# The end of a second attention: reciprocals ahead of an addition, a last output projection in three banks, statistics beside it

## Chip, cores and metric

The kernel runs as one program on the 8 cores of a Trainium2 chip. Each pair of cores takes one of 4 batch elements; the cores don't exchange data. The metric is the device time of the slowest core in microseconds, lower is better.

## The reference, cut to what matters

A small model of two layers on 709 tokens of 256 values (1 class token, 196 image patches, 512 text tokens): embedding, attention, feed-forward, attention, feed-forward. The change lies in the last addition of the second attention and at the entry of the second feed-forward:

```python
h = h + _L1_attn_ref(_layernorm(h), Wq, bq, Wk, bk, Wv, bv, Wc, bc)   # 16 heads of 64
h = h + _L1_ffn_ref(_layernorm(h), norm1_w, w1, act_scale, act_bias, norm2_w, w2)
# inside the attention; softmax over axis 2, the queries:
attn = softmax(scores + mask, axis=2)
heads = einsum('bhqk,bhkd->bhqd', attn, v)
return heads @ Wc + bc
```

`_layernorm` subtracts the mean of a token's 256 values and divides by the root of their variance plus a small constant. The scores matrix has its keys on the partitions, so the softmax's sum runs along the free dimension, and its reciprocal scales rows of v.

## The kernel before, in words

The program is a row of stages, each a block of its own: embedding, projections, the first attention's heads and output, first feed-forward (`stage_ffn0`), second attention (`stage_attn1`), second feed-forward (`stage_ffn1`). A block ends on all engines before the next begins. From the second attention on, each core owns 355 of its element's tokens, kept in `k.hown` as three tiles of 128 tokens x 256 (`OWN_TILES` = 3).

`stage_attn1` works through 8 pairs of heads. For each pair there are scores for six tiles of keys (S0 to S5), the maxima on VectorE (L2106), exponentials on ScalarE with the sum as a second output (L2059), reciprocals of the sums, v times these reciprocals on GpSimd, the products with v on TensorE (V0 to V5), a copy of the result to `hT` on ScalarE, and the output projection (W) that TensorE writes to `psP` and VectorE adds to `k.hown` (L2151). Every engine runs its own loop over one list of steps; a step of one pair stands between steps of another. For the last pair the list is `LAST_ORDER`. There the reciprocals come tile by tile (L0 to L5 in the list: `dve.reciprocal` on L2146, GpSimd's product on L2037 in place of the whole v, TensorE's `last_pv` on L2251 into `psL`), the copy stands on L2076, and three projections are left: W of pair 5, W+ of pair 6, W++ of pair 7. `out` (L2267) makes each projection as three tiles side by side in `psP`, with one signal at the end; VectorE adds all 768 columns in one instruction.

`stage_ffn(k, True)` then begins with L1501 on VectorE, the statistics of the three tiles (`norm_stats`, L683 and L686) and on ScalarE the root of the variances (L1701), in front of which stands the load of the root's table, as the exponentials used another. `norm_terms` takes the reciprocal of that root (L1509) and normalizes the first tile; everything else of the stage hangs on it. Its end is the down projection (L1813) and the last addition (L1619), stored at once.

Of the kernel before, what the change touches and what calls it, by code (L numbers as in the profile page):

```python
# [13 lines left out]
P = 128  # L14
# [14 lines left out]
D = 256  # L29
# [649 lines left out]
def norm_stats(dve, h, tiles, st6, mv, s_st, s_bn, known=None):  # L679

    todo = tiles if known is None else known
    for t in range(todo):
        dve.bn_stats(st6[:, t, :], h[:, t, :]).then_inc(s_bn, 1)  # L683
    dve.wait_ge(s_bn, todo)
    for t in range(tiles):
        dve.bn_aggr(mv[:, t, :], st6[:, t, :]).then_inc(s_st, 1)  # L686
# [747 lines left out]
def stage_ffn(k, second):  # L1434
# [6 lines left out]
    with ExitStack() as ctx:  # L1441
# [43 lines left out]
        with nc.Block() as block:  # L1485
# [13 lines left out]
            def _(dve):  # L1499
# [16 lines left out]
                        dve.wait_ge(s_r2, 1)  # L1516
                        dve.tensor_tensor(ss[:, ts], ss[:, ts], mv[:, ts, 1], ALU.mult).then_inc(s_ss, 1)

                if second:
                    norm_stats(dve, h, TL, st6, mv, s_st, s_bn)  # L1520
                norm_terms()

                def tokens(b):
# [127 lines left out]
            def _(act):  # L1651
# [45 lines left out]
                        act.activation(hT[:, s, HALVES[half]], ps_[:, 0:512], ACT.Copy).then_inc(s_hT, 1)  # L1697

                if second:
                    act.wait_ge(s_st, TL)  # L1700
                    act.activation(sd[:, 0:TL], mv[:, 0:TL, 1], ACT.Sqrt, bias=k.epsc[:, 0:1]).then_inc(s_sd, 1)  # L1701
                else:

                    act.activation(uc[:, 3:4], k.epsc[:, 0:1], func)
# [171 lines left out]
LAST_ORDER = "S0 u V0 S1 V1 V2 S2 S3 W L0 V3 V4 V5 L1 S4 L2 L3 S5 W+ L4 L5 W++".split()  # L1876


def period_steps(it):

    if it in (0, PAIRS - 1):
        return FIRST_ORDER if it == 0 else LAST_ORDER
    return [what for what in ORDER if what != "v" or it < PAIRS - 2]


# [30 lines left out]
def stage_attn1(k, heads):  # L1916
# [4 lines left out]
    with ExitStack() as ctx:  # L1921
# [33 lines left out]
        s_q, s_k, s_v, s_qo, s_ko, s_vo = sem("q_made"), sem("k_made"), sem("v_made"), sem("q_out"), sem("k_out"), sem("v_out")  # L1955
        s_S, s_max, s_exp, s_rcp, s_vp = sem("scores"), sem("maxima"), sem("exps"), sem("recips"), sem("vp_ready")
        s_pv, s_hT, s_W, s_h = sem("pv"), sem("hT_ready"), sem("out_projected"), sem("h_added")

        def has(it, what):

# [3 lines left out]
        def of_out(it, what):  # L1964
            return it - 2 + what.count("+")

        def steps():
            for it in range(-1, PAIRS):
                for what in period_steps(it):
                    if has(it, what):  # L1970
                        yield it, what

# [6 lines left out]
        with nc.Block() as block:  # L1979
# [60 lines left out]
            @block.scalar  # L2040
            def _(act):
                for t in range(TILES):
                    act.wait_ge(s_tr, t + 1)
                    act.activation(xT[:, :, t * P:(t + 1) * P],
                                   psS[:, t % 4 * BANK:t % 4 * BANK + D].rearrange("p (c n) -> p c n", c=DC), ACT.Copy).then_inc(s_xT, 1)
                act.wait_ge(s_init, 4)
                for it, what in steps():
                    s = it % 2
                    if what[0] == "S":
                        j = int(what[1])  # L2050
                        rows, w = K_ROWS[j], WIDTH[j]
                        for hh in range(2):
                            u = 2 * j + hh
                            act.wait_ge(s_max, 12 * it + u + 1)
                            if j == 0 and hh == 0 and it >= 2:
                                act.wait_ge(s_pv, it - 1)
                            if j > 0:
                                act.wait_ge(s_exp, 12 * it + u - 1)
                            act.activation(e[0:rows, s, hh, E_AT[j]:E_AT[j] + w], masked[0:rows, u % 4, 0:w], ACT.Exp,  # L2059
                                           bias=negm[0:rows, s, u:u + 1], scale=-1.0, accum_out=sums[0:rows, s, u:u + 1]).then_inc(s_exp, 1)  # L2060
                    elif what == "k":

                        m = it + 1
                        act.wait_ge(s_k, m + 1)

                        made = psP[:, made_at:made_at + T] if m else psS[:, 2 * BANK + made_at:2 * BANK + made_at + T]
                        act.activation(kk[:, 1 - s, :], made, ACT.Identity, bias=bk[:, m:m + 1]).then_inc(s_ko, 1)  # L2067
                    elif what == "V5":
                        act.wait_ge(s_pv, it)
                        if it >= 3:  # L2070
                            act.wait_ge(s_W, it - 2)
                        act.activation(hT[:, 1 - s, 0:OWN_T], psO[:, 0:OWN_T], ACT.Copy).then_inc(s_hT, 1)
                    elif what == "L5":
                        act.wait_ge(s_pvl, 1)
                        act.wait_ge(s_W, it - 1)
                        act.activation(hT[:, s, 0:OWN_T], psL[:, 0:OWN_T], ACT.Copy).then_inc(s_hT, 1)  # L2076

            @block.vector
            def _(dve):
# [11 lines left out]
                dve.tensor_copy(k.hown[:, :, :], psS[:, 0:OWN_TILES * D].rearrange("p (c n) -> p c n", n=D)).then_inc(s_own, 1)  # L2091
                dve.wait_ge(s_init, 4)
                dve.wait_ge(s_mask, sum(len(parts) for parts in MASKS))
                for it, what in steps():
                    s = it % 2
                    o = 1 - s
                    m = it + 1
# [10 lines left out]
                    elif what == "q":  # L2108

                        dve.wait_ge(s_q, m + 1)  # L2110
                        full = (NT - 1) * OWN
                        out = q[:, o, 0:2 * OWN_T].rearrange("p (two n) -> p two n", two=2)
                        dve.tensor_scalar(out[:, :, 0:full].rearrange("p two (c n) -> p two c n", n=OWN),
                                          psP[:, made_at:made_at + 2 * full].rearrange("p (c two n) -> p two c n", two=2, n=OWN),
                                          bq[:, m:m + 1], DK ** -0.5, ALU.add, ALU.mult)
                        dve.tensor_scalar(out[:, :, full:OWN_T], psP[:, made_at + 2 * full:made_at + 2 * OWN_T].rearrange("p (two n) -> p two n", two=2),
                                          bq[:, m:m + 1], DK ** -0.5, ALU.add, ALU.mult).then_inc(s_qo, 1)
                    elif what == "k":
                        dve.wait_ge(s_qo, m + 1)
                        upper_part(dve, q_parts[0][:, o, :], q[:, o, :]).then_inc(s_qu, 1)  # L2120
                        if m == 0:

                            dve.wait_ge(s_qu, 1)
                            rest_part(dve, q_parts[1][:, o, :], q[:, o, :], q_parts[0][:, o, :]).then_inc(s_qr, 1)
                    elif what == "K":
                        dve.wait_ge(s_ko, m + 1)
                        upper_part(dve, k_parts[0][:, o, :], kk[:, o, 0:SPLIT_KEYS]).then_inc(s_ku, 1)
                    elif what in ("v", "u"):
                        if what == "u":
                            m = it  # L2130
                        dve.wait_ge(s_v, m + 1)
                        if m >= 2:
                            dve.wait_ge(s_vp, m - 1)
                        dve.tensor_tensor(v[:, m % 2, :, :], psP[:, 0:TP].rearrange("p (c n) -> p c n", n=P),
                                          bv[:, m * P:(m + 1) * P].unsqueeze(1).to_broadcast([P, NT, P]), ALU.add).then_inc(s_vo, 1)
                    elif what == "R":
                        dve.wait_ge(s_exp, 12 * it + 12)
                        if it >= 2:
                            dve.wait_ge(s_vp, it - 1)
                        dve.reciprocal(rs[:, s, :], sums[:, s, :]).then_inc(s_rcp, 1)  # L2140
                    elif what[0] == "L":
                        j = int(what[1])
                        dve.wait_ge(s_exp, 12 * it + 2 * j + 2)
                        if j == 0:
                            dve.wait_ge(s_vp, it - 1)
                        dve.reciprocal(rs[:, s, 2 * j:2 * j + 2], sums[:, s, 2 * j:2 * j + 2]).then_inc(s_rcl, 1)  # L2146
                    elif what[0] == "W":
                        p = of_out(it, what)
                        dve.wait_ge(s_W, p + 1)
                        dve.wait_ge(s_h, p + 1)  # L2150
                        dve.tensor_tensor(k.hown[:, :, :], k.hown[:, :, :], psP[:, 0:OWN_TILES * D].rearrange("p (c n) -> p c n", n=D), ALU.add).then_inc(s_h, 1)  # L2151

            @block.tensor
            def _(pe):
# [101 lines left out]
                def out(it, p):  # L2256
# [10 lines left out]
                        last = pe.matmul(psP[:, c * D:(c + 1) * D], hT[:, p % 2, c * P:(c + 1) * P], wc[:, p, :], start=True, stop=True)  # L2267
                    last.then_inc(s_W, 1)

                for it, what in steps():  # L2270
                    s = it % 2
                    if what[0] == "S":
                        scores(it, s, int(what[1]))
                    elif what in ("q", "k", "v", "u"):
                        project(it, 1 - s, what)
                    elif what[0] == "V":
                        pv(it, 1 - s, int(what[1]))
                    elif what[0] == "L":
                        last_pv(s, int(what[1]))
                    elif what[0] == "W":  # L2280
                        out(it, of_out(it, what))

# [62 lines left out]
```

## Time and profile before

| | |
|---|---|
| time, median of 2 runs | 501.91 us (501.38 to 502.43) |
| profiled execution, slowest core | 501.1 us |
| span of its slowest core (5) | 499.4 us |
| spans of the 8 cores | 488.9 to 499.4 us |
| busy on core 5: PE, DVE, ACT, POOL | 78%, 68%, 57%, 36% |

The span runs from the first to the last instruction of a core; the time also has what lies around it. PE is TensorE, DVE is VectorE, ACT is ScalarE, POOL is GpSimd. The busy shares are averages over stages of quite different kinds and say little about a place of some 10 us; that place has to be read in the timeline. A row's duration can overlap the next row of the same engine a little, and TensorE's ends are modelled.

### The profile page before, as it was taken

Reading aid. Unit: us, or ns where it says so; the run is one execution under the profiler, and the core shown is the slowest. Engines: PE = TensorE matmul, PEld = TensorE weight load, DVE = VectorE, ACT = ScalarE, POOL = GpSimd, SP = SyncE. Lnnn points to the kernel's source line nnn. Section 1 sums busy time; section 2 is a strip of 40 time slices with the busy share of each in tenths; the row PEclk is TensorE's granted clock in tenths of the full one; section 3 lists DMA queues with packets and bytes.
Section 4 is the critical chain, followed back from the end, with each engine's and each line's share of the span. In section 5 each row is a group of like instructions: output and inputs, shape, how many; then the busy total and the mean of one; then the engine's idle time right before and its main releaser. Section 6 shows DMA issues by size and latency. Waiting matters only on the chain. (4 is left out here: it accounts for less than half of the span.)

```text
span 499.4 us, 8984 instructions; the slowest of 8 cores (488.9 to 499.4 us)
## 1 busy us (share of the span) xinstructions
PE 389.7 (78%) x3071; PEld 242.8 (49%) x3071; DVE 341.0 (68%) x1134; ACT 287.0 (57%) x567; POOL 181.2 (36%) x312
## 2 busy tenths in 40 slices
PE   0497397878888998998867577499999999996235
PEld 0366254444444444444344234487777777664013
DVE  3365687799968978977223888866656665761793
ACT  1244593388858777777511668426565566552464
POOL 7000208657457477412340144423433343311100
PEclk9975599599999999999978789799999999998656
DMA  8891046366675125168103300100000000000001
GB/s 172 210 293 30 0 88 151 51 92 99 87 56 80 32 51 80 30 147 190 13 0 118 127 0 2 53 1 1 1 2 1 2 2 0 1 2 0 0 1 33
DMA packets 94192, 28.72 MB, mean 58 GB/s; under 512 B 82163, under 2 KB 91786, under 8 KB 94146
## 3 DMA queue, kind: packets, MB, share of 16 engines
q1 hardware_dynamic: 92874, 26.65, 26.1%
q10 hardware_dynamic: 1272, 1.48, 1.5%
q8 instruction: 25, 0.41, 0.3%
q14 instruction: 21, 0.17, 0.1%
HBM read 17.76 MB, written 3.48 MB: 43 GB/s over the span
## 5 line engine op out<-in xcount | busy, mean ns | idle before, releaser
L1061 ACT ACTIVATE heads_e<-heads_psB 128x512 f32<-128x512 f32 (+3 forms) x160 | 86.1, 561 | 31.5 <-PE heads_psB L1229 30.1
L2059 ACT ACTIVATE attn_e<-attn_masked_scores,attn_negm 128x709 f32<-128x709 f32 (+5 forms) x96 | 58.5, 611 | 50.4 <-DVE attn_negm L2106 50.4
L1229 PE MATMUL heads_psB<-heads_qkT 98*128 98x197 bf16 (+2 forms) x320 | 56.2, 265 | 11.8 <-ACT heads_e L1061 9.8
L2106 DVE CUSTOM_DVE_ANT_0 attn_masked_scores<-attn_psS,attn_mask 128x709 f32<-128x709 f32 (+5 forms) x96 | 49.3, 560 | 23.6 <-PE attn_psS L2193 13.9
L1118 DVE CUSTOM_DVE_ANT_0 heads_masked<-heads_psA,raw_mask 128x454 bf16<-128x454 f32 (+3 forms) x128 | 50.3, 424 | 16.7 <-PE heads_psA L1218 16.3
L1218 PE MATMUL heads_psA<-heads_qkT 96*128 96x454 bf16 (+6 forms) x256 | 56.3, 304 | 3.7 <-DMA heads_qkT<-raw_stack 1.7
L1246 PE MATMUL heads_psO<-heads_e,heads_v 128*32 128x197 f32 (+5 forms) x640 | 50.1, 370 | 1.5 <-ACT heads_oT L1041 1.5
L1113 DVE TENSOR_REDUCE heads_mpart<-heads_psA 128x1 f32<-128x512 f32 x64 | 41.5, 652 | 4.1 <-PE heads_psA L1218 3.9
L1229 PEld LDWEIGHTS heads_psB<-heads_qkT 98*128 98x128 bf16 x320 | 26.1, 98 | 34.3 <-ACT heads_qkT L1034 17.4
L1007 POOL TENSOR_SCALAR_AFFINE_SELECT heads_e<-heads_e 128x512 f32<-128x512 f32 (+1 forms) x48 | 27.3, 607 | 35.3 <-ACT heads_e L1061 35.3
L1218 PEld LDWEIGHTS heads_psA<-heads_qkT 96*128 96x128 bf16 (+1 forms) x256 | 19.8, 103 | 33.1 <-DVE heads_mpart L1113 12.1
L1857 POOL TENSOR_TENSOR attn_q_rest<-raw_raw,attn_q_upper 128x710 fp32r<-128x710 f32 x7 | 11.8, 1692 | 39.0 <-DVE attn_q_upper L1852 39.0
L1034 ACT ACTIVATE heads_qkT<-heads_psM 2x710 bf16<-2x710 bf16 x32 | 24.1, 754 | 2.8 <-PE heads_psM L1197 1.9
L1118 DVE CUSTOM_DVE_ANT_0 heads_masked<-heads_psA,raw_mask,heads_mpart 128x128 bf16<-128x128 f32 x64 | 24.4, 381 | 0.0
L1246 PEld LDWEIGHTS heads_psO<-heads_e,heads_v 128*32 128x32 f32 x640 | 16.9, 108 | 15.1 <-issue 11.8
L2229 PE MATMUL attn_psP<-all_wv,raw_raw 128*128 128x128 f32 x192 | 23.5, 279 | 0.2 <-DVE all_h_own L2151 0.2
L2229 PEld LDWEIGHTS attn_psP<-all_wv,raw_raw 128*128 128x128 f32 x192 | 22.1, 192 | 2.8 <-ACT raw_raw L2067 2.2
L2193 PE MATMUL attn_psS<-raw_raw 64*128 64x454 f32 (+3 forms) x128 | 20.3, 413 | 1.7 <-DVE attn_negm L2106 1.7
L993 POOL TENSOR_TENSOR all_att<-heads_w 128x128 f32<-128x128 f32 (+1 forms) x16 | 6.2, 388 | 39.2 <-DVE heads_w L1149 39.2
L2241 PE MATMUL attn_psO<-attn_e,attn_vp 128*64 128x355 f32 (+5 forms) x168 | 18.7, 342 | 0.0
L2059 ACT ACTIVATION_READ_ACCUMULATOR attn_e<-attn_masked_scores,attn_negm 128x1 f32 (+1 forms) x96 | 17.9, 186 | 0.0
L572 PE MATMUL embed_ps_tab<-all_identf,embed_emb 28*128 28x28 f32 x2 | 0.5, 278 | 19.7 <-DMA embed_fus<-in_L_txt_fus_w 19.7
(381 smaller groups left out, 934.0 us busy)
## 6 DMA issues: line engine op xcount, KB each, us to landing
front_w<-in_L_ffn_w SPq DMA_DIRECT2D x2, 1024.0 KB, 14.3
q_scratch<-qkv_o SPq DMA_DIRECT2D x6, 256.0 KB, 2.1
raw_raw<-q_scratch SPq DMA_DIRECT2D x32, 48.0 KB, 2.9
front_w<-in_L_ffn_w_gate SPq DMA_DIRECT2D x1, 1024.0 KB, 18.0
front_w<-in_L_ffn_w_up SPq DMA_DIRECT2D x1, 1024.0 KB, 21.5
front_w<-in_L_ffn_w_down SPq DMA_DIRECT2D x1, 1024.0 KB, 17.6
all_wq<-in_L_attn_Wq SPq DMA_DIRECT2D x2, 512.0 KB, 8.6
all_wk<-in_L_attn_Wk SPq DMA_DIRECT2D x2, 512.0 KB, 8.4
```

The source lines that it names most:

```text
L1007: pool.affine_select(out=block, in_=block, compare_op=ALU.is_ge, fill=0.0, base=0, pattern=[[0, QH], [1, min(P, cols)]], channel_multiplie ...
L1034: act.activation(qT[96:98, n // QH % 2, n % QH, 0:T + 1], psMb[96:98, 0:T + 1], ACT.Copy).then_inc(s_mT, 1)
L1061: act.activation(e[:, s, r, B_AT[u]:B_AT[u] + B_COLS[u]], psB[:, (r + u) % 2, 0:B_COLS[u]], ACT.Exp, scale=HD ** -0.5).then_inc(s_exp, 1)
L1113: last = dve.tensor_reduce(far, scores, AX.X, ALU.max, negate=True)
L1118: last = dve.tensor_tensor_reduce(masked[0:rows, M_AT[i]:M_AT[i] + cols], scores, mask[0:rows, end - cols:end], -1.0, far if k0 else 3e38, ...
L1218: last = pe.matmul(psA[0:rows, bank, at:at + cols], qT[0:96, s, r, Q_AT[i]:Q_AT[i] + rows], kT[0:96, s, k0:k0 + cols], start=True, stop=True)
L1229: last = pe.matmul(psB[:, (r + u) % 2, at:at + cols], kT[0:ST, s, j * P:(j + 1) * P], qT[0:ST, s, r, q0:q0 + cols], start=True, stop=True)
L1246: last = pe.matmul(psO[32 * r:32 * r + 32, bank, c0:c0 + cols], v[:, s, j, :], e[:, s, r, at:at + cols], start=(j == 0), stop=final)
L2059: act.activation(e[0:rows, s, hh, E_AT[j]:E_AT[j] + w], masked[0:rows, u % 4, 0:w], ACT.Exp, bias=negm[0:rows, s, u:u + 1], scale=-1.0, ac ...
L2106: dve.tensor_tensor_reduce(masked[0:rows, u % 4, 0:w], psS[0:rows, b0:b0 + w], mask[0:rows, K_AT[j]:K_AT[j] + w], -1.0, 3e38, ALU.add, ALU ...
L2193: last = pe.matmul(psS[0:rows, at[hh]:at[hh] + 2 * Q_OWN[j]], kk[dims[hh], s, keys], q[dims[hh], s, :].rearrange("p (two n) -> p two n", t ...
L2229: last = pe.matmul(psP[:, t * P:(t + 1) * P], xT[:, c, t * P:(t + 1) * P], w_pair(wv, c, m), start=(c == 0), stop=(c == DC - 1))
```

## The change

1. VectorE has a list of its own, `VECTOR_LAST`, in which the reciprocals L4 and L5 of the last pair stand ahead of the addition W+ of pair 6. The other engines keep `LAST_ORDER`.
2. The last projection, W++, goes to three banks of `psS`, one tile in each, with a signal for each tile (`last_out`). It waits for the last maxima, which read `psS`, and no longer for pair 6's addition.
3. VectorE adds each tile by itself and takes its statistics and their aggregation at once, each step waiting for the one before it. The statistics at the head of the second feed-forward fall away, and so does ScalarE's wait for them.
4. ScalarE does a root of one column, into `root0`, behind the last exponentials and ahead of its wait for the last products, which puts the load of the root's table there.

```diff
-                if second:
-                    norm_stats(dve, h, TL, st6, mv, s_st, s_bn)
                 norm_terms()
...
                 if second:
-                    act.wait_ge(s_st, TL)
                     act.activation(sd[:, 0:TL], mv[:, 0:TL, 1], ACT.Sqrt, bias=k.epsc[:, 0:1]).then_inc(s_sd, 1)
...
 LAST_ORDER = "S0 u V0 S1 V1 V2 S2 S3 W L0 V3 V4 V5 L1 S4 L2 L3 S5 W+ L4 L5 W++".split()
+VECTOR_LAST = "S0 u V0 S1 V1 V2 S2 S3 W L0 V3 V4 V5 L1 S4 L2 L3 S5 L4 L5 W+ W++".split()
...
+        s_Wl, s_hl, s_bn, s_st = sem("last_out_projected"), sem("last_h_added"), sem("bn"), sem("stats")
+        st6, root0 = sb("st6", [P, OWN_TILES, 6]), sb("root0", [P, 1])
...
                     elif what == "L5":
+                        act.activation(root0[:, :], k.epsc[:, 0:1], ACT.Sqrt)
                         act.wait_ge(s_pvl, 1)
                         act.wait_ge(s_W, it - 1)
                         act.activation(hT[:, s, 0:OWN_T], psL[:, 0:OWN_T], ACT.Copy).then_inc(s_hT, 1)
...
-                for it, what in steps():
+                for it, what in steps(VECTOR_LAST):
...
+                    elif what == "W++":
+                        dve.wait_ge(s_h, PAIRS)
+                        for c in range(OWN_TILES):
+                            dve.wait_ge(s_Wl, c + 1)
+                            dve.tensor_tensor(k.hown[:, c, :], k.hown[:, c, :], psS[:, c * BANK:c * BANK + D], ALU.add).then_inc(s_hl, 1)
+                            dve.wait_ge(s_hl, c + 1)
+                            dve.bn_stats(st6[:, c, :], k.hown[:, c, :]).then_inc(s_bn, 1)
+                            dve.wait_ge(s_bn, c + 1)
+                            dve.bn_aggr(k.mv[:, c, :], st6[:, c, :]).then_inc(s_st, 1)
...
+                def last_out(p):
+
+                    pe.wait_ge(s_hT, p + 1)
+                    pe.wait_ge(s_max, 12 * PAIRS)
+                    for c in range(OWN_TILES):
+                        pe.matmul(psS[:, c * BANK:c * BANK + D], hT[:, p % 2, c * P:(c + 1) * P], wc[:, p, :], start=True, stop=True).then_inc(s_Wl, 1)
...
+                    elif what == "W++":
+                        last_out(of_out(it, what))
```

## Rows read from the trace of the kernel before

**Rows 1.** The cores: span and mean granted TensorE clock.

```profile
core 0: 497.5 us, clock 0.883
...
core 5: 499.4 us, clock 0.894
```

**Rows 2.** Timeline, core 5: start, duration, engine, line, instruction; in brackets idle time before.

```profile
454.92 1.56 PE L2267 MATMUL attn_psP<-all_wc,attn_hT 128*128 128x256 f32 x6
...
455.90 0.18 ACT L2059 ACTIVATION_READ_ACCUMULATOR attn_e<-attn_masked_scores,attn_negm 69x1 f32 x1
456.52 0.95 DVE L2151 TENSOR_TENSOR all_h_own<-all_h_own,attn_psP 128x768 f32<-128x768 f32 x1 [1.10 <-PE attn_psP L2267]
457.39 0.22 DVE L2146 RECIPROCAL attn_rs<-attn_sums 128x2 f32<-128x2 f32 x2
457.63 0.76 POOL L2037 TENSOR_TENSOR all_att<-attn_v,attn_rs 128x128 f32<-128x128 f32 x2 [3.49 <-DVE attn_rs L2146]
...
458.08 0.67 PE L2251 MATMUL attn_psL<-attn_e,all_att 128*64 128x99 f32 x8 [1.60 <-POOL all_att L2037]
...
458.80 0.47 ACT L2076 ACTIVATE attn_hT<-attn_psL 128x355 f32<-128x355 f32 x1 [2.71 <-PE attn_psL L2251]
...
459.32 2.93 PE L2267 MATMUL attn_psP<-all_wc,attn_hT 128*128 128x256 f32 x6 [0.57 <-ACT attn_hT L2076]
462.28 0.95 DVE L2151 TENSOR_TENSOR all_h_own<-all_h_own,attn_psP 128x768 f32<-128x768 f32 x1 [4.67 <-PE attn_psP L2267]
...
463.52 1.28 ACT L1701 ACT_TABLE_LOAD   x1 [4.26 <-PEq L1979]
...
463.63 1.07 DVE L683 BATCH_NORM_STATS2 ffn_st<-all_h_own 128x6 f32<-128x256 f32 x3
...
465.08 0.30 ACT L1701 ACTIVATE all_token_sd<-all_token_stats,all_epsc 128x3 f32<-128x3 f32 x1 [0.28 <-DVE all_token_stats L686]
465.41 0.18 DVE L1509 RECIPROCAL ffn_tk<-all_token_sd 128x3 f32<-128x3 f32 x1 [0.36 <-ACT all_token_sd L1701]
```

**Rows 3.** Timeline, core 0, the same place.

```profile
458.72 1.56 PE L2267 MATMUL attn_psP<-all_wc,attn_hT 128*128 128x256 f32 x6 [0.57 <-ACT attn_hT L2076]
460.32 0.95 DVE L2151 TENSOR_TENSOR all_h_own<-all_h_own,attn_psP 128x768 f32<-128x768 f32 x1 [3.30 <-PE attn_psP L2267]
...
463.45 0.18 DVE L1509 RECIPROCAL ffn_tk<-all_token_sd 128x3 f32<-128x3 f32 x1 [0.36 <-ACT all_token_sd L1701]
```

**Rows 4.** Timeline of TensorE, last projection's first two instructions: core 5, core 0.

```profile
459.32 1.22 PE L2267 MATMUL attn_psP<-all_wc,attn_hT 128*128 128x256 f32 x2 [0.57 <-ACT attn_hT L2076]
...
458.72 0.70 PE L2267 MATMUL attn_psP<-all_wc,attn_hT 128*128 128x256 f32 x2 [0.57 <-ACT attn_hT L2076]
```

**Rows 5.** Timeline of VectorE, core 5, first feed-forward stage's end.

```profile
316.03 0.45 DVE L1619 SCALAR_TENSOR_TENSOR all_h_res<-ffn_psD,ffn_co,all_h_res 128x256 f32<-128x256 f32 x1
...
317.08 0.45 DVE L1619 SCALAR_TENSOR_TENSOR all_h_res<-ffn_psD,ffn_co,all_h_res 128x256 f32<-128x256 f32 x1
...
318.03 0.18 DVE L1641 BATCH_NORM_AGGREGATE all_token_stats<-ffn_st 128x2 f32<-128x6 f32 x1
```

**Rows 6.** Timeline of ScalarE, core 5, the same stage's end.

```profile
314.70 1.28 ACT L1738 ACT_TABLE_LOAD   x1
315.99 0.20 ACT L1738 ACTIVATE ffn_uc<-all_epsc 128x1 f32<-128x1 f32 x1
```

**Rows 7.** Groups of ScalarE's instructions: count, busy us, mean ns, idle before.

```profile
L692 ACT ACTIVATE qkv_sd<-qkv_mv,all_epsc 128x6 f32<-128x6 f32 x1 | 0.3, 300 | 3.3 <-DVE qkv_mv L686 3.3
```

**Rows 8.** Windows of core 5: length, busy us and instructions by engine, PEclk, DMA.

```profile
455.00:457.00 2.00, 1.48 (x6) 0.98 (x6) 0.86 (x5) 0.78 (x4) 0.00 (x0) 1.00 0.00 0
...
459.00:461.00 2.00, 1.68 (x4) 1.42 (x5) 0.00 (x0) 0.26 (x1) 0.00 (x0) 0.50 0.00 0
```

**Rows 9.** The source line L1619, core 5, then core 0: ns, first to last start.

```profile
L1619 DVE SCALAR_TENSOR_TENSOR all_h_own<-ffn_psD,ffn_co,all_h_own x3: 479/483/484, 492.7 to 496.8; 128x256 f32<-128x256 f32 x3
...
L1619 DVE SCALAR_TENSOR_TENSOR all_h_own<-ffn_psD,ffn_co,all_h_own x3: 477/484/484, 490.7 to 494.9; 128x256 f32<-128x256 f32 x3
```

More of the change, by code:

```diff
@@ L1876, with period_steps @@
 LAST_ORDER = "S0 u V0 S1 V1 V2 S2 S3 W L0 V3 V4 V5 L1 S4 L2 L3 S5 W+ L4 L5 W++".split()
-def period_steps(it):
+VECTOR_LAST = "S0 u V0 S1 V1 V2 S2 S3 W L0 V3 V4 V5 L1 S4 L2 L3 S5 L4 L5 W+ W++".split()
+def period_steps(it, last=LAST_ORDER):
     if it in (0, PAIRS - 1):
-        return FIRST_ORDER if it == 0 else LAST_ORDER
+        return FIRST_ORDER if it == 0 else last
     return [what for what in ORDER if what != "v" or it < PAIRS - 2]
@@ L1965, in of_out, with steps @@
             return it - 2 + what.count("+")
-        def steps():
+        def steps(last=LAST_ORDER):
             for it in range(-1, PAIRS):
-                for what in period_steps(it):
+                for what in period_steps(it, last):
                     if has(it, what):
```

## The prediction

> **What bounds the kernel now.** I looked first at the cores, since the time is that of the slowest one: core 5 with 499.4 us, and core 0 with 497.5 us as a second one to compare with [rows 1]. The profiled execution took 501.1 us, so 1.7 us lie around the span of core 5; the median of the runs shown is 501.91 us, 0.8 us more. I make the sum on the profiled execution and carry its difference over to that median.
>
> Then the timeline of core 5 around the end of the second attention [rows 2]. The reader is to see one string of single steps in it. VectorE adds the projection of pair 6 at 456.52 us for 0.95 us. Only behind that, at 457.39, come the two last pairs of reciprocals, then GpSimd (457.63), TensorE's last products (458.08), ScalarE's copy (458.80), the last projection (459.32, 2.93 us), its addition (462.28, 0.95 us), the change of stage (0.29 us from 463.23 to 463.52), a table load, three statistics and their aggregation, the root at 465.08, and the reciprocal of L1509 at 465.41. No two of these big steps overlap, so a microsecond saved here is a microsecond of the core, if the stage behind it keeps its length. It should: from L1509 to the last addition (L1619) core 5 needs 496.8 - 465.4 = 31.4 us, and core 0, which comes there 2 us earlier, 494.9 - 463.45 = 31.45 us [rows 2, 3, 9].
>
> **The change, part by part.**
>
> *Reciprocals ahead of the addition.* The exponentials' last sum is read until 455.90 + 0.18 = 456.08 [rows 2]. The last pair's reciprocal can start at 456.10 and takes 0.15 us (two together show 0.22); that of tile 4 goes earlier still. GpSimd starts 0.08 us after that reciprocal's end (its first product starts at 457.63, with the first reciprocal from 457.39) and takes 0.40 us: 456.33 to 456.73. TensorE has pair 6's projection until 454.92 + 1.56 = 456.48, then tile 4's products, and tile 5's from 456.78; they end about 457.1. So the copy to hT could start at 457.14 in place of 458.80, 1.66 us earlier. What is now queued behind a waiting instruction: pair 6's addition stands behind a reciprocal that waits until 456.08, but its own input is there only at 456.5, so that costs nothing, and nobody but the last addition waits for it (before, TensorE's last projection did too, and had it 1.8 us too early to matter).
>
> *The table load moved into the attention.* ScalarE now loads the root's table and does one dummy root right behind the last exponential, ahead of the copy to hT. The load takes 1.28 us: 456.08 to 457.37. A like pair of instructions stands at the end of the first feed-forward stage: load at 314.70, dummy root of 0.20 us at 315.99 [rows 6]. So 457.38 + 0.20 = 457.58, and as ScalarE's instructions overlap a little, I take 457.55 for the copy. The wait for TensorE (457.14) is over by then: of the 1.66 us, 0.4 us are given to the load, and the copy comes 1.25 us earlier (bounds: 1.66 if the load were free, 1.0 if it started 0.25 us late).
>
> The Trainium skill, "ScalarE: Activation LUTs", section "What ACT_TABLE_LOAD costs", says that a switch of tables costs about 1283 ns of load and about 1380 ns of drain. By that rule the copy would start near 456.08 + 2.66 + 0.20 = 458.94, and what the reciprocals save would be gone. The trace agrees with the load and shows no drain between a load and the next instruction: 314.70 to 315.99 is 1.29 us [rows 6].
>
> *Last projection in three banks, each tile added with its statistics at once.* TensorE starts 0.52 us after the copy (458.80 to 459.32), so at 458.07. The first of three tiles ends after 1.22 us on core 5, where the engine ran at the lower level of its clock, and after 0.70 us on core 0 [rows 4]. From there VectorE sets the pace: the first feed-forward stage has the same three steps for 256 columns (scaled addition out of PSUM, statistics, aggregation), from one addition to the next 317.08 - 316.03 = 1.05 us, and from the last addition to the end of its aggregation 318.03 + 0.18 - 317.08 = 1.13 us [rows 5]. That is 2 x 1.05 + 1.13 = 3.23 us; TensorE's 0.85 us for a further tile, (2.93 - 1.22) / 2, hides below it. A plain addition of 256 columns may be cheaper than the scaled one of 0.45 to 0.48 us: a third of the 768 columns is 0.32 us, which would take 3 x 0.15 = 0.45 us off. I stay with the row of the same shape.
> - Core 5 at the low clock: 458.07 + 1.22 + 0.03 + 3.23 = 462.55, against 462.28 + 0.95 = 463.23 now. Gain 0.68 us, of which 1.25 come from the copy and 0.57 are given back.
> - Core 0 at the full clock: its last projection needs 1.56 us and its addition ends at 461.27 [rows 3]. With the same 1.25 us it starts at 457.47, and 0.70 + 0.03 + 3.23 give 461.43: 0.16 us later than now. Here the early copy is wholly eaten up, since the statistics moved ahead of the stage's change and only little of them lies beside TensorE.
>
> *The entry of the last stage.* Now 465.41 - 463.52 = 1.89 us pass from its first instruction to L1509. Without the load (1.28), the statistics (1.07) and their aggregation, only the root is left, 0.30 us and 0.03 us to the reciprocal; L1501 (0.15 us) lies beside it. 0.33 us: gain 1.56 us. That the next stage's root needs no load of its own is what the rows of the earlier stages say: L692's root in the second stage comes behind L462's with no load between them, and no load stands on that line [rows 7]. The two new rows of memory and the four semaphores are costed at nothing; no instruction on the path touches them otherwise.
>
> *Sum.* Core 5: 0.68 + 1.56 = 2.2 us. Core 0: -0.16 + 1.56 = 1.4 us. If core 5's last projection falls in a stretch at full clock after the change, its gain is 0.52 us more, 2.8 us. In the trace the clock of core 5 is at half in 459 to 461 us, that is 1.2 of 2.4 GHz [rows 8], behind pauses of 1.60 and 0.57 us [rows 2]. Which core is slowest, and at which clock, differs from run to run, so I take 2.0 us: 501.91 - 2.0 = 499.9 us (499.1 for the profiled execution). Own range of this case: 1.2 to 3.3 us, 498.6 to 500.7.
>
> **The rivals.**
> 1. *The load isn't moved but doubled*: a second one is put at the last stage's entry. Then 1.28 of the 1.56 us come back: gain 0.9 us on core 5, 0.1 on core 0, 501.4 us. For it: each stage is its own block. Against it: L692 [rows 7].
> 2. *The load costs more than its row*, with a drain behind it. The copy would start at 458.94 us, no earlier than now, and of the 2.2 us 0.8 are left, on core 0 nothing; 501.3 us. The skill's rule above is this case. Against it stand the 1.29 us of [rows 6].
> 3. *Slower: TensorE's clock falls earlier.* If the half-clock stretch that begins on core 5 at 459 us began before pair 6's projection, 4.1 us earlier on the path, that projection would take 2.93 in place of 1.56 us, tile 4's and 5's products some 0.7 us more, and the last projection's first tile 0.52 us more than on a core at full clock: 1.37 + 0.7 + 0.52 = 2.6 us, of which 0.4 us go into the time that the table load has spare. 2.2 us against a gain of 1.4 us: 0.8 us slower, 502.7 us. It decides from a fall about 4 us ahead of the last projection. For it: core 5's fall is near already. Against it: the change takes a pause of 1.6 us away from TensorE there, and at 455 to 457 us the clock was full [rows 8].
> 4. *The gain is lost behind L1509*, in a wait that comes at a fixed time or a clock that falls in the last stage: 501.5 us. Against it: the equal 31.4 us of two cores at different times [rows 9].
>
> **How the numbers follow.** Forecast 0.68 (499.9 us), rival 1 0.07, rival 2 0.07, rival 3 0.07, rival 4 0.06, anything else 0.05. The range takes the forecast's own from 498.6, 0.3 lower for the cheaper addition and the spread of the runs (501.38 to 502.43), and up to 501.9 so that rivals 1, 2 and 4 lie in it and rival 3 doesn't: 498.3 to 501.9. All cases lie within 3 us of now, and about 2% (10 us) is what a measurement of this kernel can tell from no change; so within 2% has 0.97, faster 0.02, slower 0.01.
>
> **What the changed kernel's profile would show.** On the slowest core: reciprocals of L2146 directly behind the last exponentials, pair 6's addition after them; a table load of 1.28 us at once behind the last exponential and the copy within 0.1 us of its dummy root's end (if the copy instead waits for TensorE, the load was hidden altogether); VectorE in cycles of 1.05 us over the three tiles, without idle time after the first; the root as first ScalarE instruction of the last stage, L1509 0.33 us behind the stage's first instruction; 31.4 us from there to the last addition. Wrong would make it: a second table load, more than 1.3 us between a load and the next instruction, or a half-clock stretch ahead of pair 6's projection.

## The result: a gain of about half a per cent

The changed kernel takes 498.49 us (median of 23 runs), the kernel before 500.77 us (22 runs, the two shown ahead among them). The ratio is 0.9941, with a 95% interval of 0.9915 to 0.9966: 2.95 us less, between 1.7 and 4.3. A second comparison (e12 below) gave 0.9968 (0.9939 to 0.9997), 1.6 us less. The forecast was 2.0 us of 501.91, a ratio of 0.9960, which lies in both intervals, below the gain of the first comparison and above that of the second. Ratios and intervals here are of undisturbed executions alone (the medians are of all), while in the executions profiled for e1, e2 and e4 some cores ran at a lower granted clock and took 10 us and more longer for the whole attention, so these three are read by the short path at its end.

The cores of the profiled execution (497.2 us), to be held against [rows 1]:

```profile
core 0: 487.0 us, clock 0.905
...
core 4: 488.7 us, clock 0.899
...
core 6: 494.8 us, clock 0.890
```

Spans differ by 10 us within one execution, in both kernels, mostly by the stages ahead of the second attention. So the effect of the edit is read from places that every core has: the end of the last exponential's sum, the copy to `hT`, L1509, and the last addition (L1619, now L1617). The timeline of core 6, the slowest, answers to [rows 2]:

```profile
453.28 1.56 PE L2279 MATMUL attn_psP<-all_wc,attn_hT 128*128 128x256 f32 x6
...
454.26 0.19 ACT L2061 ACTIVATION_READ_ACCUMULATOR attn_e<-attn_masked_scores,attn_negm 69x1 f32 x1
454.46 1.28 ACT L2076 ACT_TABLE_LOAD   x1
454.48 0.17 DVE L2149 RECIPROCAL attn_rs<-attn_sums 128x2 f32<-128x2 f32 x1 [0.62 <-ACT attn_e L2061]
454.72 0.40 POOL L2039 TENSOR_TENSOR all_att<-attn_v,attn_rs 128x128 f32<-128x128 f32 x1 [0.39 <-DVE attn_rs L2149]
...
454.77 0.72 PE L2263 MATMUL attn_psL<-attn_e,all_att 128*64 128x99 f32 x8
454.88 0.95 DVE L2163 TENSOR_TENSOR all_h_own<-all_h_own,attn_psP 128x768 f32<-128x768 f32 x1 [0.23 <-PE attn_psP L2279]
...
455.76 0.20 ACT L2076 ACTIVATE attn_root<-all_epsc 128x1 f32<-128x1 f32 x1
455.87 0.45 ACT L2079 ACTIVATE attn_hT<-attn_psL 128x355 f32<-128x355 f32 x1
...
456.37 1.56 PE L2287 MATMUL attn_psS<-all_wc,attn_hT 128*128 128x256 f32 x6 [0.88 <-ACT attn_hT L2079]
457.18 0.42 DVE L2154 TENSOR_TENSOR all_h_own<-all_h_own,attn_psS 128x256 f32<-128x256 f32 x1 [1.34 <-PE attn_psS L2287]
457.63 0.43 DVE L2156 BATCH_NORM_STATS2 attn_st<-all_h_own 128x6 f32<-128x256 f32 x1
458.09 0.18 DVE L2158 BATCH_NORM_AGGREGATE all_token_stats<-attn_st 128x2 f32<-128x6 f32 x1
458.19 0.39 DVE L2154 TENSOR_TENSOR all_h_own<-all_h_own,attn_psS 128x256 f32<-128x256 f32 x1
...
460.06 0.18 DVE L2158 BATCH_NORM_AGGREGATE all_token_stats<-attn_st 128x2 f32<-128x6 f32 x1
...
460.54 0.30 ACT L1698 ACTIVATE all_token_sd<-all_token_stats,all_epsc 128x3 f32<-128x3 f32 x1 [4.22 <-PEq L1981]
...
460.87 0.18 DVE L1509 RECIPROCAL ffn_tk<-all_token_sd 128x3 f32<-128x3 f32 x1 [0.15 <-ACT all_token_sd L1698]
```

The reciprocal starts right behind the sum's end (454.45), and pair 6's addition behind it. TensorE's products end at 455.49, but the copy starts only at 455.87: ScalarE is held by the load and the dummy root. So TensorE's pause of 1.60 us ahead of the products [rows 2] is gone, and the one ahead of the last projection has grown from 0.57 to 0.88 us. VectorE goes from step to step from 457.18 to 460.24, while TensorE has been done since 457.93. And the last stage goes from its first instruction to L1509 in 0.33 us, with no load. From the sum's end to L1509 it is 6.43 us, on all 8 cores within 0.02 us. Before it was 7.96 us on six cores and 9.32 us on two, those whose last projection ran at half clock [rows 2, 3].

The second thing that changed is not in the edit's place. Timeline of TensorE's last down projection, then the window that holds it (PEclk is the third number from the end): core 6 and core 4.

```profile
488.89 3.29 PE L1810 MATMUL ffn_psD<-all_w2T,ffn_hT 128*128 128x256 bf16 x16
...
488.00:490.00 2.00, 1.92 (x14) 1.64 (x15) 0.66 (x2) 1.08 (x2) 0.00 (x0) 0.50 0.21 69
```

```profile
484.18 1.91 PE L1810 MATMUL ffn_psD<-all_w2T,ffn_hT 128*128 128x256 bf16 x16
...
484.00:486.00 2.00, 2.00 (x22) 1.65 (x20) 0.77 (x2) 1.08 (x2) 0.00 (x0) 1.00 0.19 66
```

On cores 4 and 7 the granted clock was back at full (2.4 GHz) when the down projection came, and the stage behind L1509 took 29.6 us. On the other six it was still at half (1.2 GHz) when the down projection began, as on all eight before, and the stage took 31.2 to 31.7 us against 31.4 to 31.5 [rows 9]. On five of these six the clock rose while the down projection ran, which took 3.15 to 3.29 us; at half clock throughout it takes 3.62 us. Held against each other at 3.62 us, the changed kernel's stage is 0.2 us longer than before, 31.68 to 31.70 us (core 5, and four cores of e12) against 31.46. Why is open; the rows only show where: VectorE's conversion of the last tile (L1614, now L1612) starts 26.65 us behind L1509 in place of 26.31.

### The profile page after: what moved, and what is told of

Its sections match the earlier page's. It is cut to its first block and busy times, and to the rows that moved or that the text cites. A ratio compares the mean times of both kernels' runs of the same rounds, so it can differ in the third digit from the quotient of the medians.

```text
span 494.8 us, 8987 instructions; the slowest of 8 cores (485.5 to 494.8 us)
## 1 busy us (share of the span) xinstructions
PE 390.7 (79%) x3071; PEld 243.9 (49%) x3071; DVE 340.9 (69%) x1136; ACT 287.1 (58%) x568; POOL 181.0 (37%) x312
## 3 DMA queue, kind: packets, MB, share of 16 engines
q1 hardware_dynamic: 92874, 26.65, 26.5%
## 5 line engine op out<-in xcount | busy, mean ns | idle before, releaser
L1229 PE MATMUL heads_psB<-heads_qkT 98*128 98x197 bf16 (+2 forms) x320 | 57.6, 271 | 11.5 <-ACT heads_e L1061 9.6
L1218 PE MATMUL heads_psA<-heads_qkT 96*128 96x454 bf16 (+6 forms) x256 | 57.6, 310 | 4.5 <-DMA heads_qkT<-raw_stack 3.3
L1197 PE MATMUL heads_psM<-all_ident,heads_mS 128*2 128x128 bf16 (+1 forms) x192 | 15.7, 219 | 0.2 <-DVE heads_mS L1132 0.2
```

Source lines behind the costliest of these rows:

```text
L1218: last = pe.matmul(psA[0:rows, bank, at:at + cols], qT[0:96, s, r, Q_AT[i]:Q_AT[i] + rows], kT[0:96, s, k0:k0 + cols], start=True, stop=True)
L1229: last = pe.matmul(psB[:, (r + u) % 2, at:at + cols], kT[0:ST, s, j * P:(j + 1) * P], qT[0:ST, s, r, q0:q0 + cols], start=True, stop=True)
```

## The experiments

All numbers are microseconds, read in the timelines of the eight cores of one profiled execution. Only e8 and e12 were timed against the kernel before in the same rounds. The others have one to three executions each, whose times scatter by more than the steps in question (e7's single one took 502.12 us, where the kernel before had a median of 498.13), so they are shown by these places alone and not by the time. "Sum to copy" and "copy to L1509" are those of cores at full clock in the last projection. The count behind them is of cores whose last projection ran wholly or partly at half clock (1.9 to 2.93 us in place of 1.56); the last column counts the cores with 29.7 us or less behind L1509.

| kernel | sum to copy | copy to L1509 | sum to L1509 | half clock, last projection | full clock, last down |
|---|---|---|---|---|---|
| before | 2.71 | 5.25 | 7.96 | 2 of 8 | 0 |
| e11, before again | 2.71 | 5.25 | 7.95 | 6 of 8 | 0 |
| e1, order only | 1.09 | 5.24 | 6.33 | 2 of 8 | 2 |
| e2, dummy root only | 2.71 | 5.25 | 7.95 | 3 of 8 | 0 |
| e3, banks and statistics only | 2.71 | 6.29 | 9.00 | 1 of 8 | 0 |
| e4, changed without dummy root | 1.08 | 6.30 | 7.38 | 0 | 6 |
| after | 1.43 | 5.00 | 6.43 | 0 | 2 |
| e12, after again | 1.43 | 5.00 | 6.43 | 0 | 1 |
| e5, dummy root behind the copy | 1.08 | 5.02 | 6.11 | 0 | 1 |
| e6, VectorE woven | 1.42 | 4.32 | 5.75 | 0 | 0 |
| e7, busy last stage | 1.43 | 5.00 | 6.43 | 0 | 8 |
| e8, e5 to e7 together | 1.09 | 4.34 | 5.43 | 0 | 8 |
| e9, e10, pause filled, old order | 2.71 | 5.25 | 7.96 | 0 of 16 | 0 |

### Which part of the change brings what: e1 to e4

**e1.** The kernel before with VectorE's own order alone.

```diff
...
-                for it, what in steps():
+                for it, what in steps(VECTOR_LAST):
```

> The kernel before with only the two reciprocals put ahead of pair 6's addition (VectorE's own list); projection, statistics and table load as before. Read from the end of the last exponential's sum to the reciprocal L1509, on cores whose last projection ran at full clock (before: 7.96 us; after: 6.43 us). Theory A (the steps add up as worked out, what the forecast missed is TensorE's clock, which falls and rises at places of its own): the copy comes 1.1 us behind the sum in place of 2.72, the rest of the path is unchanged, so 6.35 us. Rival B (the reordering moves the clock as well): the last projection is at full clock on all 8 cores, where it was at half on 2 of 8 before, and the last down projection is at full clock on some cores.

Measured: 6.33 us, 1.09 of it to the copy. On core 4:

```profile
449.53 0.47 ACT L2079 ACTIVATE attn_hT<-attn_psL 128x355 f32<-128x355 f32 x1 [1.09 <-PE attn_psL L2254]
...
450.05 1.56 PE L2270 MATMUL attn_psP<-all_wc,attn_hT 128*128 128x256 f32 x6 [0.57 <-ACT attn_hT L2079]
...
452.88 1.28 ACT L1701 ACT_TABLE_LOAD   x1 [2.89 <-PEq L1982]
...
454.77 0.17 DVE L1509 RECIPROCAL ffn_tk<-all_token_sd 128x3 f32<-128x3 f32 x1 [0.36 <-ACT all_token_sd L1701]
```

Everything behind the copy is as before (5.24 us). So moving two reciprocals ahead of one addition in a list brings 1.62 us, more than the whole change at full clock (1.53 us). Against rival B's letter, two cores, 0 and 1, still had their last projection at half clock. There the clock had fallen earlier. TensorE on core 0 of e1, pair 6's projection, the products, the last projection:

```profile
464.52 2.59 PE L2270 MATMUL attn_psP<-all_wc,attn_hT 128*128 128x256 f32 x6
467.04 0.76 PE L2254 MATMUL attn_psL<-attn_e,all_att 128*64 128x99 f32 x8
468.37 2.93 PE L2270 MATMUL attn_psP<-all_wc,attn_hT 128*128 128x256 f32 x6 [0.57 <-ACT attn_hT L2079]
```

Pair 6's projection took 2.59 us in place of 1.56, and 2.82 us on core 1: a half-clock stretch that begins at the place which rival 3 of the prediction named. On both, the attention from its first reciprocal to the last sum took 154.6 to 154.9 us, where cores 2 to 5 took 136.4 to 137.6. But cores 6 and 7 took 150.2 us and had their last projection at full clock, so the longer attention alone doesn't explain it. Cores 5 and 7 had the last down projection at full clock, which no core of a kernel with the old order had.

**e2.** The kernel before with the dummy root alone, ahead of the last copy.

```diff
...
                     elif what == "L5":
+                        act.activation(root0[:, :], k.epsc[:, 0:1], ACT.Sqrt)
                         act.wait_ge(s_pvl, 1)
```

> The kernel before with only the dummy root (and with it the table load) ahead of the last copy to hT. Both theories: the load ends 1.2 us before TensorE's products do, so the copy stays at 2.72 us behind the last sum; at the entry of the last stage the load of before (1.28 us) lay beside the statistics and their aggregation (till 1.5 us into the stage), so nothing is saved there either: 7.96 us to L1509, within 0.05 us. If the forecast's reading (load gone = gain by itself) held, it would be up to 1.2 us less.

Measured: 7.95 us, nothing gained. Core 2, entry of the last stage:

```profile
467.31 1.07 DVE L683 BATCH_NORM_STATS2 ffn_st<-all_h_own 128x6 f32<-128x256 f32 x3
468.42 0.31 DVE L686 BATCH_NORM_AGGREGATE all_token_stats<-ffn_st 128x2 f32<-128x6 f32 x3
468.76 0.30 ACT L1701 ACTIVATE all_token_sd<-all_token_stats,all_epsc 128x3 f32<-128x3 f32 x1 [4.45 <-DVE all_token_stats L686]
469.09 0.18 DVE L1509 RECIPROCAL ffn_tk<-all_token_sd 128x3 f32<-128x3 f32 x1 [0.36 <-ACT all_token_sd L1701]
```

ScalarE is idle for 4.45 us here and waits for the aggregation, as in [rows 2] it did for 0.28 us behind the load. The load lay beside the statistics; taking it away alone opens nothing.

**e3.** The changed kernel without the new order and without the dummy root: three banks, and the statistics beside them.

```diff
-                for it, what in steps(VECTOR_LAST):
+                for it, what in steps():
...
-                        act.activation(root0[:, :], k.epsc[:, 0:1], ACT.Sqrt)
```

> The changed kernel with VectorE in the old order and without the dummy root: only the three banks and the statistics beside them are left. Both theories: the copy at 2.72 us behind the last sum; from the copy to L1509 5.0 us plus the load that now stands alone at the stage's entry, 1.3 us: 6.3 us in place of 5.2, so 9.0 us to L1509, 1.1 us slower than before. A clock theory (B) adds: half clock in the last projection on about 2 of 8 cores, as before.

Measured: 9.00 us, 1.04 us slower than before at full clock. The one core at half clock had 9.53 us, against 9.32 before. So the half clock costs 0.53 us here and 1.36 us there: the prediction's reading, that VectorE's row of steps waits for the first tile alone, where the old addition waits for all three.

**e4.** The changed kernel without the dummy root.

```diff
-                        act.activation(root0[:, :], k.epsc[:, 0:1], ACT.Sqrt)
```

> The changed kernel without the dummy root. The copy then waits for TensorE alone, 1.1 to 1.2 us behind the last sum in place of 1.4 to 1.6, and the load stands alone at the last stage's entry: + 1.3 us. 7.3 to 7.4 us to L1509 against 6.43 with the dummy root, so the load's move is worth 0.9 us of the change's 1.5. Theory A: last stage behind L1509 31.2 to 31.7 us on most cores, 29.6 on any whose last down projection meets the full clock; which ones is not tied to the edit.

Measured: 7.38 us. The load stands alone at the last stage's entry (a group of ScalarE's, core 0; its idle time before it says that it waited for the change of stage):

```profile
L1698 ACT ACT_TABLE_LOAD x1 | 1.3, 1283 | 4.2 <-PEq L1981 4.2
```

So the moved load is worth 0.95 us, but only because the statistics, moved too, no longer cover it. Taken together, banks, statistics and load bring 6.33 - 6.43 = -0.10 us at full clock. At half clock they would take off 1.36 - 0.53 = 0.83 us more, by the rows of before and e3, so 0.73 us; that is an estimate, as no core of the changed kernel had its last projection at half clock. The 29.7 us behind L1509 stood on six of eight cores, the most of any kernel that wasn't made for it.

### What is still on the path: e5, e6

**e5.** The dummy root behind the copy.

```diff
-                        act.activation(root0[:, :], k.epsc[:, 0:1], ACT.Sqrt)
...
                         act.activation(hT[:, s, 0:OWN_T], psL[:, 0:OWN_T], ACT.Copy).then_inc(s_hT, 1)
+                        act.activation(root0[:, :], k.epsc[:, 0:1], ACT.Sqrt)
```

> The changed kernel with the dummy root behind the copy to hT in place of ahead of it, so that the load lies beside the last projection. The copy then waits for TensorE alone: 0.3 to 0.4 us earlier, and L1509 with it: 6.05 to 6.1 us from the last exponential's sum in place of 6.43. If the load had cost nothing where it was, no difference.

Measured: 6.11 us. Core 2, copy, load and last projection:

```profile
446.49 0.47 ACT L2078 ACTIVATE attn_hT<-attn_psL 128x355 f32<-128x355 f32 x1 [1.09 <-PE attn_psL L2263]
446.98 1.28 ACT L2079 ACT_TABLE_LOAD   x1
...
447.01 1.56 PE L2287 MATMUL attn_psS<-all_wc,attn_hT 128*128 128x256 f32 x6 [0.57 <-ACT attn_hT L2078]
```

The load now lies wholly beside the last projection. Where the change put it, it cost 0.32 us.

**e6.** The nine small VectorE instructions in another order, each waiting only for its own input.

```diff
-                        for c in range(OWN_TILES):
+                        for kind, c in ("a0", "a1", "s0", "a2", "s1", "g0", "s2", "g1", "g2"):
...
```

Here a is the addition, s the statistics and g the aggregation of a tile.

> The changed kernel with the nine small VectorE instructions of the last addition woven (add 0, add 1, statistics 0, add 2, statistics 1, aggregate 0, ...), so that none waits for the one just ahead of it. If VectorE's row of dependent steps sets the pace behind the first tile (2.97 us for three tiles in the changed kernel, in cycles of 0.99 us), it shrinks to about 2.4 us and L1509 comes 0.5 to 0.6 us earlier. If TensorE's tiles set it, no difference.

Measured: 5.75 us, 0.68 less. VectorE on core 7:

```profile
455.13 0.78 DVE L2156 TENSOR_TENSOR all_h_own<-all_h_own,attn_psS 128x256 f32<-128x256 f32 x2 [1.34 <-PE attn_psS L2291]
455.83 0.42 DVE L2159 BATCH_NORM_STATS2 attn_st<-all_h_own 128x6 f32<-128x256 f32 x1
456.17 0.40 DVE L2156 TENSOR_TENSOR all_h_own<-all_h_own,attn_psS 128x256 f32<-128x256 f32 x1
...
457.21 0.30 DVE L2162 BATCH_NORM_AGGREGATE all_token_stats<-attn_st 128x2 f32<-128x6 f32 x2
```

The same nine instructions take 2.38 us (455.13 to 457.51) in place of 3.06. Their own durations are alike. What goes is time between the starts of two instructions, where the second no longer needs what the first writes: from statistics to the addition that doesn't depend on it is 0.34 us (455.83 to 456.17), from statistics to its aggregation in the changed kernel 0.46 us.

### The clock: e7, e9 to e12

**e7.** The changed kernel with 25 matmuls that nobody reads, in the last stage.

```diff
+                    if second and t in (3, 4):
+                        for _ in range(WARM[t - 3]):      # (20, 5)
+                            pe.matmul(psD[:, 1, D:2 * D], k.ident[:, :], firstT[:, 0, 0:D], start=True, stop=True)
```

> The changed kernel with 25 more matmuls in the last stage (256 columns each, into a part of a bank that nobody reads), 20 in TensorE's 5.6 us pause ahead of the transposes of the second tile and 5 in the pause ahead of the third's. Theory A (what moves the last stage between 31.4 and 29.6 us is the clock of the last down projection, 3.1 to 3.3 us at 1.2 GHz and 1.9 us or less at 2.4): the clock is full there on most cores, the stage behind L1509 takes 29.6 to 30.2 us. Rival: the 29.6 us of two cores had another cause; then it stays at 31.2 to 31.7 or grows.

Measured: 29.4 to 29.7 us behind L1509 on all eight cores, and the last down projection in 1.91 us on each. On core 6:

```profile
495.77 1.91 PE L1813 MATMUL ffn_psD<-all_w2T,ffn_hT 128*128 128x256 bf16 x16
```

So the 29.6 us of cores 4 and 7 of the changed kernel were the clock of the last down projection: 3.62 - 1.91 = 1.71 us of the 1.8 us between 31.46 and 29.64.

**e9 and e10.** The kernel before, its order and path kept, with three idle matmuls in TensorE's pause ahead of tile 4's products.

```diff
+                    if j == 4:
+                        pe.wait_ge(s_max, 12 * (PAIRS - 1) + 10)
+                        for _ in range(3):
+                            pe.matmul(psS[:, 0:D], wc[:, 0, 0:P], wc[:, 1, :], start=True, stop=True)
```

> The kernel before with three idle float32 matmuls of 256 columns in TensorE's pause of 1.6 us between pair 6's projection and the last pair's products of tile 4 (into a part of psS that nobody reads any more). The path is not touched: 7.96 us from the last exponential's sum to L1509 at full clock, 9.32 at half. Open is why the last projection ran at half clock on 6 of 24 cores of the kernels with the old order (before, e2, e3) and on none of 48 of after, e4 to e8. Theory P: it hangs on the pauses around that place, which the reordering shortened; then this kernel has at most one of 8 cores at half clock. Rival Q: it hangs on where the path stands in time, or on chance; then about 2 of 8.

> The same kernel as e9 once more, for 8 more cores. Theory P: at most one of 8 at half clock in the last projection. Rival Q: about 2 of 8.

**e11.** The kernel before, unchanged.

> The kernel before, profiled once more for the clock's places alone: both theories expect 7.96 us from the last sum to L1509 at full clock, 9.32 at half, about 2 of 8 cores at half; behind L1509 31.4 us, and no core at 29.6.

TensorE on core 0 of e11 (pair 6's projection and the last one), then of e9 (first the idle matmuls, then the last products and the last projection). A float32 matmul has two rows here, so that x6 is three of them:

```profile
444.08 1.56 PE L2267 MATMUL attn_psP<-all_wc,attn_hT 128*128 128x256 f32 x6
448.48 2.93 PE L2267 MATMUL attn_psP<-all_wc,attn_hT 128*128 128x256 f32 x6 [0.57 <-ACT attn_hT L2076]
```

```profile
452.56 1.46 PE L2251 MATMUL attn_psS<-all_wc 128*128 128x256 f32 x6
454.33 0.67 PE L2255 MATMUL attn_psL<-attn_e,all_att 128*64 128x99 f32 x8 [0.31 <-POOL all_att L2037]
455.56 1.56 PE L2271 MATMUL attn_psP<-all_wc,attn_hT 128*128 128x256 f32 x6 [0.57 <-ACT attn_hT L2076]
```

Measured: none of 16 cores at half clock, with the path at 7.96 us as before. The kernels with the old order and the pause open had 12 of 32 (before, e2, e3, e11; 9 of 24 without e2), at least one in each execution, and six of eight in e11, on the same chip as e9 and e10. If the cores were independent of each other, none of 16 would come by chance about once in 2000 times; cores of one execution needn't be, so the odds are weaker than that. Filling the pause of 1.6 us is enough, and the change fills it in its own way: tile 4's products, which can start behind pair 6's projection, and tile 5's follow at once. None of 56 cores of after, e4 to e8 and e12 was at half clock there. Theory P is borne out for a fall behind pair 6's projection; why the clock fell ahead of it on two cores of e1 stays open. The Trainium skill, "TensorE: Matmul & The Clock Gate", says in its Part 1 that the clock follows how busy the engine has been a short time before. By that, idle matmuls should keep it up, and e7 (1.91 us for the last down projection on all eight cores) and e9 (1.56 us for the last projection) agree.

**e12.** The changed kernel again, timed in five rounds.

> The changed kernel once more, profiled and timed against the kernel before. 6.43 us from the last sum to L1509 on all cores, none at half clock in the last projection; behind L1509 31.2 to 31.7 us, on 1 to 3 of 8 cores 29.6. Theory A (1.5 us from the path, the rest from the clock's places): ratio 0.993 to 0.997. Rival: a further gain that the path's rows don't show, ratio 0.991 or less.

Measured: 0.9968 (0.9939 to 0.9997), 495.76 us against 496.77: theory A's band of 0.993 to 0.997, though the interval reaches beyond it towards no gain. The rival's 0.991 lies outside the interval. One core of eight had 29.7 us behind L1509.

### The three together: e8

> The changed kernel with the dummy root behind the copy, VectorE's last steps woven and the 25 matmuls in the last stage. If the three add up: 0.35 + 0.55 us to L1509 and 1.5 us behind it, 2.4 us less than the changed kernel and some 5 us less than the kernel before (ratio 0.990). If only the clock's luck had moved the last stage: 0.9 us less than the changed kernel, ratio 0.993.

Measured: 491.03 us against 498.13 us of the kernel before in the same rounds, ratio 0.9870 (0.9825 to 0.9915), 4.2 to 8.7 us less. The path takes 5.43 us, 1.00 us less than the changed kernel, and the stage behind L1509 29.2 to 29.4 us on all eight cores. The last down projection took 1.91 us on all of them. The interval doesn't overlap e12's (0.9939 to 0.9997) and meets that of the first comparison at its edge (0.9915). e8 and the changed kernel weren't timed in the same rounds, and e8 and e12 ran on different chips, so that e8 is the faster of the two rests on these intervals together with the profile's places, 1.00 us on the path and 0.2 to 2.5 us behind it. TensorE on core 0, first the 20 idle matmuls and at last the down projection:

```profile
472.48 4.21 PE L1825 MATMUL ffn_psD<-all_w1T,all_ident 128*128 128x256 bf16 x20
478.27 0.62 PE L1797 MATMUL ffn_psH<-all_ident,ffn_hq 128*128 128x128 bf16 x8 [1.59 <-ACT ffn_hT L1694]
...
482.20 1.91 PE L1813 MATMUL ffn_psD<-all_w2T,ffn_hT 128*128 128x256 bf16 x16
```

## Why the prediction was right in its path and wrong in its size

**The path, step by step.** The copy was put 1.47 us behind the sum's end (457.55 against 456.08): it is 1.43. TensorE alone would have allowed it at 1.06 by the forecast, and does at 1.08 (e5). The load takes 1.28 us and the dummy root starts 1.30 us behind the load's start; the drain of rival 2, for which the prediction names the Trainium skill, "ScalarE: Activation LUTs", section "What ACT_TABLE_LOAD costs", isn't there. From the copy to L1509 the forecast had 0.52 + 0.73 + 3.23 + 0.29 + 0.33 = 5.10 us, measured is 5.00. Two misses offset each other in it: VectorE's first addition starts 0.81 us behind the projection's start where 0.73 was put, and its nine steps take 3.06 us where 3.23 was put, in cycles of 0.98 to 1.01 us for 1.05. In sum 6.57 forecast, 6.43 measured: a gain of 1.53 us at full clock for 1.4, and of 2.90 us for 2.8 where a core goes from half to full clock.

**The step that failed** is the sum's last one, "Which core is slowest, and at which clock, differs from run to run, so I take 2.0 us: 501.91 - 2.0 = 499.9 us". The changed kernel's median is 498.49, 1.4 us below it, and both terms had a part in that.

*The starting value.* 501.91 us is the median of two runs. The median of 22 is 500.77, so 1.1 of the 1.4 us were there before the change did anything; against 500.77, a time of 499.9 would have been a gain of only 0.9 us. The spread that the prediction counted, 501.38 to 502.43, was that of the same two runs; 13 of the 22 lie below it.

*The gain.* 2.0 us was picked between the 1.4, 2.2 and 2.8 us of single cores without counting which core would be at which clock, and the last stage was to keep its 31.4 us. That 2.0 lies in both intervals is therefore in part luck. I put the change's effect on the clock at nothing. The runs show in its place two stretches whose clock differs:
- in the last projection, half clock on 12 of 32 cores with the old order and the pause open, and on none of 56 with the new order in kernels that have the three banks too (e1, the order alone, had 2 of 8). One core's gain there is 1.36 us on the old path. The pause that does it was in rows 2 (1.60 us); I named it in the sum and used it against rival 3, but gave it no term;
- in the last down projection, full clock from its start on 3 of 16 cores of the changed kernel (after and e12), on none of 48 with the old order (before, e2, e3, e9, e10, e11). One core's gain there is about 1.8 us. That the change does this is likely and not shown: e1 had 2 such cores of 8, e4 6, e5 1, e6 none, and no run separates which part of it matters.

How much that makes can be read by core, from the second attention's first reciprocal to the start of the last addition: a mean of 177.0 us in before and e11, and 174.8 us in after and e12. The 2.2 us are 1.53 us of path at full clock, 0.62 us of half clock gone from the last projection, and 0.35 us of the stage behind L1509, less 0.3 us by which the attention ahead of the last sum was longer. That is inside both intervals, though the metric is that of the slowest core and not this mean. Whether the first comparison's 2.95 us hold more than that can't be told from an interval 2.6 us wide.

**A reading that was right in sum and wrong in its parts.** I booked 1.56 us for the last stage's entry, load and statistics together, and it came. But the prediction says that no two of the big steps overlap, and load and statistics lay beside each other in [rows 2], so that neither is a saving by itself: e2 shows that the load alone brings nothing, e3 that the statistics alone lose 1.04 us. At full clock, the gain is all from the order (1.62 us); the rest takes 0.10 us back and would pay only at half clock.

**The rivals.** No second load (rival 1), no drain (2). Rival 3's fall ahead of pair 6's projection was seen on two cores of e1 and on none of the changed kernel. Rival 4 fell in the main: the last stage became shorter where the clock rose, and 0.2 us longer where it didn't.

## What to carry to other kernels

Look first for an instruction that stands in a queue ahead of one on the path and has no hurry itself: moving it behind cost nothing here and brought 1.62 us, where the three other edits together brought nothing at full clock. Where a chain of short dependent instructions sets the pace, weave the chains of independent tiles (3.06 to 2.38 us here). And where TensorE's short bursts close a stage, count its clock as a term of the sum: here the same projection took 1.6 or 2.9 us by its clock, and three idle matmuls in the pause ahead kept it at 1.6 and cost the path nothing (7.96 us with and without them). Take the starting value of such a sum from more than two runs when the gain looked for is smaller than their spread.

## What the runs showed of the hardware that I had not expected

- With three float32 matmuls of 256 columns (1.46 us) in one pause of 1.6 us, none of 16 cores had half clock in the last projection (e9, e10); without them 12 of 32 had.
- With 25 small matmuls that nobody reads, the last stage took 29.4 to 29.7 us behind L1509 on all eight cores of e7, where 13 of 16 cores of the same kernel without them took 31.1 to 31.7.
- On VectorE a dependent step starts 0.42 to 0.46 us behind a statistics or an addition of 256 columns (after), an independent one 0.31 to 0.35 us (e6): about 0.1 us for each dependence.
